# The last half of the out-projection, moved ahead of row tile 3's transposes at a head's end

## The chip, the cores and the metric

The kernel runs on one core of one Trainium2 chip. The metric is the device time of one execution in microseconds, the median of three timed runs. A core has five engines with instruction queues of their own, each working in order: TensorE (PE, with its weight loads shown as PEld), VectorE (DVE), ScalarE (ACT), GpSimd (POOL) and SyncE (SP, which issues DMAs here). They meet only at semaphores.

## The reference

One transformer block on 1024 tokens of width 256, with 16 heads of 128:

```python
xn = _layernorm(x)
q, k, v = (xn @ Wq), (xn @ Wk), (xn @ Wv)              # each to (T, 16, 128)
q, k = rmsnorm(q, q_rms_w), rmsnorm(k, k_rms_w)
scores = einsum('bthd,bshd->bhts', q, k) / sqrt(128) + alibi_bias, causal
attn = softmax(scores)
y = rmsnorm(einsum('bhts,bshd->bhtd', attn, v), subln_w)
x = x + y.reshape(B, T, 16 * 128) @ Wproj + ffn(xn)    # ffn: an fp8 matmul of width 256
```

## The kernel before

Tokens are cut into 8 row tiles of 128. The kernel goes head by head; per head it makes scores, probabilities and the product with v, and projects the normalized y of the head straight into the fp32 sum `acc`. Nearly every product is done as three matmuls on operands that are split in a high and a low part (lines 549 to 551: hi by hi, lo by hi, hi by lo).

A head `h` has eight steps `s`. In step `s` one row tile is handled, in the order 7, 0, 6, 1, 5, 2, 4, 3 (`ORDER`), so that the last step, s = 7, has row tile 3 with four column blocks. One row tile passes through the engines as follows:

- PE writes the scores to PSUM (`score`, into `score_big` or `score_small`).
- DVE adds the bias and takes the row maximum (`mask`, line 1101), writing `probs`.
- ACT takes the exponential in place (`exps`, line 883).
- PE transposes the probabilities, in chunks of up to four 128x128 blocks (`transpose_probs`, line 634), into one of two PSUM banks `pT_ps`.
- ACT copies a chunk as the high part (`probs_hi`, line 891), then DVE subtracts for the low part (`probs_lo`, line 1110).
- PE multiplies by v (`attend`), for row tiles 7, 6, 1, 0 (g = 0) in steps 5 and 6 of the same head, and for 5, 4, 3, 2 (g = 1) in steps 0 and 1 of the next head. The second of these waits until all low parts of the head are there.

Into the same steps the order, which is written out by hand for each engine, weaves work of the neighbours: the q, k, v projection of the next head (`project`, `copy_qkv`, `norm_qk`, `transpose_qk`), and the out-projection of the head before (`project_out(h - 1, ...)`), in four parts of six matmuls of 256 columns: g 0 or 1, half 0 or 1. The last of them, `project_out(h - 1, 1 - par, 1, 1, h)`, goes to the bank `misc`. It waits (`bank_free`) until DVE has read the transposed k of `transpose_qk` 3 from that bank. Its reader is `add_out(h - 1, 1, 1)` on DVE, which stands in step 0 of the following head, behind two `mask` instructions.

What matters at the seam between two heads is the order on each engine. PE: scores of the next head's row tile 7 (1024 columns, `score_big`), then the transposes of row tile 3, the last out-projection half, the scores of row tile 0, one `project`, the first half of `attend` for g = 1, and then the transposes of the next head's row tile 7. ACT: the high part of row tile 3, one `copy_qkv`, the exponential of row tile 7. DVE: the low part of row tile 3, the mask of row tile 7, the mask of row tile 0, `add_out`.

Head 0 has an order of its own without an out-projection. Heads 1 to 14 have the seam described. In head 15 (`last`) the out-projection half already stands ahead of the transposes; after it, only tail work follows. Heads 2 to 13 run in a loop over pairs of heads (`Fori`).

Of the kernel before, what the change touches and what calls it, by code (L numbers as in the profile page):

```python
# [13 lines left out]
def build_block(nc, x, wq, wk, wv, wproj, q_w, k_w, sub_w, ffn_w, ffn_ws, ffn_xs, out):  # L14
# [48 lines left out]
    def misc_done(h, job):  # L63

        if isinstance(h, int) and h < 0:
            return int(job[3]) + 1
        if isinstance(h, int) and h == 0:
            return NPAIR + MISC_FIRST.index(job) + 1
        base = NPAIR + len(MISC_FIRST) + (h - 1) * len(MISC)
        if isinstance(h, int) and h == H - 1:  # L70
            return base + MISC_LAST.index(job) + 1
        if isinstance(h, int) and h == H:
            return base - len(MISC) + len(MISC_LAST) + MISC_TAIL.index(job) + 1
        return base + MISC.index(job) + 1
# [7 lines left out]
    with ctx:  # L82
# [207 lines left out]
        def job_ps(h, job):  # L290
            return {"yT": yT_ps[:, :], "qkv": qkv_ps[:, :], "small": score_small[:, :], "big0": score_big[:, 0:4 * P],
                    "big1": score_big[:, 4 * P:8 * P]}.get(bank_of(h, job), misc[:, :])
# [11 lines left out]
        def is_last(h):  # L304
            return isinstance(h, int) and h == H - 1
# [240 lines left out]
        def _(pe):  # L546
            def product(dst, a_hi, a_lo, b_hi, b_lo, start=True, stop=True):

                pe.matmul(dst, a_hi, b_hi, start=start, stop=False)  # L549
                pe.matmul(dst, a_hi, b_lo, start=False, stop=False)  # L550
                return pe.matmul(dst, a_lo, b_hi, start=False, stop=stop)  # L551

            def bank_free(h, job):

                if isinstance(h, int) and h < 0:
                    return
                tail = isinstance(h, int) and h == H
                jobs = MISC_TAIL if tail else MISC_LAST if is_last(h) else MISC
                if isinstance(h, int) and h == 0:
                    jobs = MISC_FIRST  # L560
                bank = bank_of(h, job)
                if tail and bank in ("small", "big0", "big1"):
                    pe.wait_ge(scores_masked, NT * H)
                    return
                same = [m for m in jobs[:jobs.index(job)] if bank_of(h, m) == bank]
                if job == "proj0a" and not tail:
                    pe.wait_ge(y_picked, 2 * h - 1)
                if job == "qkT1":
                    past(pe, y_picked, 2 * h)
                if tail and bank == "qkv":  # L570
                    pe.wait_ge(y_meaned, 2 * h - 1)
                if same:
                    pe.wait_ge(misc_read, misc_done(h, same[-1]))
                elif bank == "qkv":
                    pe.wait_ge(qkv_read, NT * (min(h + 2, H) if isinstance(h, int) else h + 2))
                elif bank == "yT" and isinstance(h, int) and h == 0:
                    pe.wait_ge(qkv_read, 2 * NT)
                elif bank == "yT":
                    pe.wait_ge(y_split, 2 * h)
                else:  # L580

                    before = "qkT3" if isinstance(h, int) and h <= 1 else "proj1b"
                    pe.wait_ge(misc_read, misc_done(h - 1, before))
# [96 lines left out]
            def project_out(h, par, g, half, now):  # L680
                bank_free(now, f"proj{g}{'ab'[half]}")
                if isinstance(now, int) and now == 1 and (g, half) == (0, 0):
                    pe.wait_ge(w8T_read, 1)
                if half == 0:
                    pe.wait_ge(y_split, 2 * h + g + 1)
                    pe.wait_ge(wp_split, h + 1)
                for r in (2 * half, 2 * half + 1):
                    at = (slice(None), g, slice(r * P, (r + 1) * P))
                    last = product(job_ps(h + 1, f"proj{g}{'ab'[half]}")[:, (r % 2) * C:(r % 2 + 1) * C], yT_hi[at], yT_lo[at],
                                   wp_hi[:, par], wp_lo[:, par])  # L690
                last.then_inc(proj_ready, 1)
# [43 lines left out]
            def transpose_w8():  # L735

                pe.wait_ge(wb_ready, 1)
                pe.wait_ge(misc_read, misc_done(0, "qkT3"))
                for o in range(KT):
                    for i in range(KT):  # L740
                        last = pe.transpose(w8T_ps[:, (i * KT + o) * P:(i * KT + o + 1) * P],
                                            wb[:, o, i * P:(i + 1) * P], ident_b[:, :])
                last.then_inc(w8T_ready, 1)
# [31 lines left out]
            def ffn(h, t):  # L775

                pe.wait_ge(xq_ready, t + 1)
                pe.wait_ge(y_split, 2 * h)
                for kt in range(KT):
                    last = pe.matmul(yT_ps[:, 0:C], xqT[:, kt, :], w8T[:, kt, :], start=kt == 0, stop=kt == KT - 1)  # L780
                last.then_inc(ffn_ready, 1)

            def head(h, par, tile, after):

                first, last = isinstance(h, int) and h == 0, is_last(h)
                if first:
                    first_head()
                    return
                for s in range(NT):
                    if s == 2 and not last:  # L790
                        project(h + 1, 1 - par, 2)
                    if s < NT - 1:
                        score(h, par, s + 1)
                    elif not last:
                        score(h + 1, 1 - par, 0)
                    if s == 0:
                        if not last and not first:
                            project(h + 1, 1 - par, 0)
                        if not first:
                            attend(h - 1, 1 - par, 1, 0)  # L800
                    if s == 1:
                        if not last and not first:
                            project(h + 1, 1 - par, 1)
                        if not first:
                            sum_y(h - 1, 0)
                            attend(h - 1, 1 - par, 1, 1)
                    if s == 3 and tile is not None:
                        ffn(h, tile)
                    if s in (2, 3, 4):
                        if not last and (first and s < 4 or s > 2 and not first):  # L810
                            project(h + 1, 1 - par, 2 * s if first else 2 * s - 2)
                        if s == 4 and not last:
                            transpose_qk(h + 1, 1 - par, 0, h)
                            transpose_qk(h + 1, 1 - par, 1, h)
                        if s < 4 and not first:
                            if s == 3 and tile is not None:
                                pe.wait_ge(ffn_added, tile + 1)
                            if s == 3:
                                sum_y(h - 1, 1)
                            project_out(h - 1, 1 - par, 0, s - 2, h)  # L820
                        if not last and not (first and s == 4):
                            project(h + 1, 1 - par, 2 * s + 1 if first else 2 * s - 1)
                    if s == 5:
                        attend(h, par, 0, 0)
                        if not last:
                            transpose_qk(h + 1, 1 - par, 2, h)
                    if s == 6:
                        if not last:
                            transpose_qk(h + 1, 1 - par, 3, h)
                        attend(h, par, 0, 1)  # L830
                        if not first:
                            project_out(h - 1, 1 - par, 1, 0, h)
                    if s == 7 and last:
                        project_out(h - 1, 1 - par, 1, 1, h)
                    transpose_probs(h, s)
                    if s == 7 and first:
                        transpose_w8()
                    if s == 7 and not first and not last:
                        project_out(h - 1, 1 - par, 1, 1, h)

            over_heads(pe, head)
            project_out(H - 1, 1, 0, 0, H)
            sum_last_y(0)
# [576 lines left out]
```

## Time and profile before

| | us |
|---|---|
| median of three runs | 524.94 (524.57 to 524.97) |
| the profiled execution's own time | 525.56 |
| span of the profiled execution | 523.8 |
| PE busy | 509.9 (97%) |
| PE weight load busy | 465.2 (89%) |
| DVE busy | 433.6 (83%) |
| ACT busy | 377.3 (72%) |
| POOL busy | 349.5 (67%) |
| two heads in the loop | 61.7 |

The span is the time from the first to the last instruction of the profiled execution; 1.76 us of its own time lie outside. Busy time is a share of the span, and a matmul's busy time overlaps the next one's, so PE at 97% says that its queue is hardly ever empty, not that it works at its peak. The period of two heads is read from the transposes of row tile 3 at 207.49 and 269.19.

### The profile page before, as it was taken

The page shows a single profiled execution, that of the slowest core. Times are in us where ns is not written, and L with a number is a line of the kernel's source. Part 1 is how long each engine was busy: PE and PEld are TensorE (multiplying, and loading weights), DVE is VectorE, ACT ScalarE, POOL GpSimd, SP SyncE. Part 2 cuts the span into 40 slices and gives each one's busy share as a digit, 9 for nine tenths or more (in the row PEclk, how much of TensorE's full clock was granted, in tenths as well). Part 3 has the DMA queues.
Part 4 walks back from the last instruction along what each step waited for, and adds up shares of the span by engine and source line. Part 5 has one row for each costly group of instructions (what it writes and reads, how often), then busy time and mean ns, then how long its engine had stood idle before and what let it go on. Part 6 is the DMA issues. An engine that isn't in the chain of part 4 may idle for free. (4 is left out here: it accounts for less than half of the span.)

```text
span 523.8 us, 11974 instructions
## 1 busy us (share of the span) xinstructions
PE 509.9 (97%) x3348; PEld 465.2 (89%) x3348; DVE 433.6 (83%) x1058; ACT 377.3 (72%) x887; POOL 349.5 (67%) x494
## 2 busy tenths in 40 slices
PE   8998999999999999999999999999999999999886
PEld 3987998999999899999989999998999999999775
DVE  5698789888888888888898888889888887988974
ACT  3778686787867768776776968678696767868650
POOL 5687885866858387783858658584885838667121
PEclk9999999999999999999999999999999999999999
DMA  5200101010010101001010000101000000000002
GB/s 155 71 2 12 31 1 41 3 41 1 2 41 0 40 0 40 1 0 40 0 40 0 19 21 0 40 0 40 0 12 28 0 10 0 11 1 1 3 0 81
DMA packets 18615, 10.84 MB, mean 21 GB/s; under 512 B 2208, under 2 KB 18592, under 8 KB 18592
## 3 DMA queue, kind: packets, MB, share of 16 engines
q1 hardware_dynamic: 17600, 10.49, 6.9%
q8 instruction: 11, 0.18, 0.1%
q10 hardware_dynamic: 992, 0.07, 0.1%
q14 instruction: 12, 0.10, 0.1%
HBM read 9.51 MB, written 1.05 MB: 20 GB/s over the span
## 5 line engine op out<-in xcount | busy, mean ns | idle before, releaser
L863 ACT ACTIVATE stage<-qkv_ps 128x384 f32<-128x384 f32 x116 | 57.2, 493 | 88.1 <-PE qkv_ps L551 88.1
L1110 DVE TENSOR_TENSOR pT_lo<-pT_ps,pT_hi 128x384 fp32r<-128x384 f32 (+2 forms) x192 | 100.8, 552 | 11.9 <-ACT pT_hi L891 11.7
L891 ACT ACTIVATE pT_hi<-pT_ps 128x384 fp32r<-128x384 f32 (+2 forms) x192 | 86.8, 486 | 28.8 <-PE pT_ps L634 28.7
L883 ACT ACTIVATE probs<-probs,neg_max 128x256 f32<-128x256 f32 (+7 forms) x128 | 99.1, 776 | 3.2 <-DVE neg_max L1101 2.3
L634 PE MATMUL pT_ps<-ident,probs 128*128 128x128 f32 x576 | 85.9, 276 | 3.9 <-ACT probs L883 2.6
L549 PE MATMUL qkv_ps<-w_hi,xT_hi 128*128 128x384 f32 x240 | 86.9, 362 | 0.0
L551 PE MATMUL qkv_ps<-w_hi,xT_lo 128*128 128x384 f32 x240 | 81.0, 337 | 0.0
L550 PE MATMUL qkv_ps<-w_lo,xT_hi 128*128 128x384 f32 x240 | 80.9, 337 | 0.0
L634 PEld LDWEIGHTS pT_ps<-ident,probs 128*128 128x128 f32 x576 | 66.3, 140 | 16.2 <-issue 5.6
L423 POOL TENSOR_TENSOR qk_r<-qk_ms,minus_half 128x4 f32<-128x4 f32 x64 | 65.0, 1016 | 16.3 <-DVE qk_ms L1077 13.7
L549 PE MATMUL yT_ps<-pT_hi,v_hi 128*128 128x256 f32 (+1 forms) x224 | 73.1, 326 | 0.4 <-DVE pT_lo L1110 0.4
L551 PE MATMUL yT_ps<-pT_hi,v_lo 128*128 128x256 f32 (+1 forms) x224 | 72.0, 322 | 0.0
L550 PE MATMUL yT_ps<-pT_lo,v_hi 128*128 128x256 f32 (+1 forms) x224 | 71.7, 320 | 0.0
L246 POOL TENSOR_TENSOR qk_n<-stage,qk_r 128x512 f32<-128x512 f32 x59 | 61.5, 1042 | 6.4 <-POOL qk_r L423 1.9
L1101 DVE CUSTOM_DVE_ANT_0 probs<-score_big,bias 128x1024 f32<-128x1024 f32 (+1 forms) x64 | 64.9, 1015 | 0.6 <-PE score_big L551 0.6
L1074 DVE TENSOR_REDUCE qk_ms<-squares 128x4 f32<-128x512 f32 x62 | 42.4, 684 | 13.5 <-ACT squares L870 13.5
L549 PE MATMUL score_big<-kT_hi,qT_hi 128*128 128x512 f32 (+2 forms) x128 | 50.2, 392 | 0.3 <-DVE kT_lo L1086 0.3
L442 POOL TENSOR_TENSOR v_lo<-stage,v_hi 128x256 fp32r<-128x256 f32 x60 | 44.4, 739 | 8.7
L549 PEld LDWEIGHTS qkv_ps<-w_hi,xT_hi 128*128 128x128 f32 x240 | 45.5, 190 | 2.8 <-ACT stage L863 2.2
L465 POOL TENSOR_TENSOR y_r<-y_ms,minus_half 128x4 f32<-128x4 f32 x32 | 32.7, 1023 | 21.2 <-DVE y_ms L1139 13.3
L550 PEld LDWEIGHTS qkv_ps<-w_lo,xT_hi 128*128 128x128 f32 x240 | 45.3, 189 | 0.1
L551 PE MATMUL score_big<-kT_hi,qT_lo 128*128 128x512 f32 (+2 forms) x128 | 45.1, 352 | 0.0
(203 smaller groups left out, 1324.2 us busy)
## 6 DMA issues: line engine op xcount, KB each, us to landing
w_raw<-in_wq SPq DMA_DIRECT2D x16, 128.0 KB, 2.3
w_raw<-in_wk SPq DMA_DIRECT2D x16, 128.0 KB, 2.3
w_raw<-in_wv SPq DMA_DIRECT2D x16, 128.0 KB, 2.4
wp_raw<-in_wproj SPq DMA_DIRECT2D x16, 128.0 KB, 2.1
acc<-in_x SPq DMA_DIRECT2D x4, 256.0 KB, 4.9
out<-acc SPq DMA_DIRECT2D x8, 128.0 KB, 1.8
w<-in_ffn_w ACTq DMA_DIRECT2D x1, 64.0 KB, 5.3
q_col<-in_q_w ACTq DMA_DIRECT2D x1, 0.5 KB, 2.9
```

The lines of the kernel that those rows point to most:

```text
L246: eng.tensor_tensor(qk_n[:, k % 2], stage_of(h, k)[:, :, 0:2 * D].rearrange("p t (a d) -> p t a d", d=D), qk_r[:, k % 2, :].rearrange("p ( ...
L423: pool.tensor_tensor(qk_r[:, k % 2, :], qk_ms[:, k % 2, :], minus_half[:, 0:4], ALU.pow).then_inc(qk_r_ready, 1)
L442: pool.tensor_tensor(v_lo[:, par, 2 * k:2 * k + 2, :], v, v_hi[:, par, 2 * k:2 * k + 2, :].bitcast(f32), ALU.subtract).then_inc(v_split, 1)
L549: pe.matmul(dst, a_hi, b_hi, start=start, stop=False)
L550: pe.matmul(dst, a_hi, b_lo, start=False, stop=False)
L551: return pe.matmul(dst, a_lo, b_hi, start=False, stop=stop)
L634: last = pe.transpose(ps[:, (j - a) * P:(j - a + 1) * P], probs[:, s % 2, j * P:(j + 1) * P], ident[:, :])
L863: act.activation(stage_of(h, k // 2)[:, k % 2, :], qkv_bank(h, k)[:, 0:3 * D], ACT.Copy).then_inc(qkv_read, 1)
L883: act.activation(probs[:, s % 2, 0:(i + 1) * P], probs[:, s % 2, 0:(i + 1) * P], ACT.Exp, bias=neg_max[:, par, s:s + 1], scale=-1.0, accum ...
L891: act.activation(pT_hi[g][:, a:b, r * P:(r + 1) * P], pT_ps[(chunk0(h, s) + k) % 2][:, 0:(b - a) * P].rearrange("p (j t) -> p j t", t=P), ...
L1101: dve.tensor_tensor_reduce(out=probs[:, s % 2, 0:w], in0=ps[:, at:at + w], in1=bias[:, par, (NT - 1 - i) * P:(NT - 1 - i) * P + w], scale= ...
L1110: dve.tensor_tensor(pT_lo[g][:, a:b, r * P:(r + 1) * P], pT_ps[(chunk0(h, s) + k) % 2][:, 0:(b - a) * P].rearrange("p (j t) -> p j t", t=P ...
```

## The change

In step 7 the last half of the out-projection is issued in front of `transpose_probs(h, 7)` in all heads, where before it stood behind it in heads 1 to 14. The lines for `first` that go were never reached, since head 0 returns earlier.

```diff
@@ -830,13 +830,9 @@
                         attend(h, par, 0, 1)
                         if not first:
                             project_out(h - 1, 1 - par, 1, 0, h)
-                    if s == 7 and last:
+                    if s == 7:
                         project_out(h - 1, 1 - par, 1, 1, h)
                     transpose_probs(h, s)
-                    if s == 7 and first:
-                        transpose_w8()
-                    if s == 7 and not first and not last:
-                        project_out(h - 1, 1 - par, 1, 1, h)
 
             over_heads(pe, head)
             project_out(H - 1, 1, 0, 0, H)
```

No instruction is added or removed, and only PE's queue changes. PE's queue at the end of a head in the loop, before; `misc<-wp_hi,yT_hi` and its neighbours are the out-projection half, `pT_ps1<-ident,probs` x4 the transposes of row tile 3:

```order
L551 MATMUL score_big<-kT_hi,qT_lo 128x512
L628 REGISTER_ALU
L79 REGISTER_ALU
L634 MATMUL pT_ps1<-ident,probs 128x128 x4
L549 MATMUL misc<-wp_hi,yT_hi 128x256
L550 MATMUL misc<-wp_lo,yT_hi 128x256
L551 MATMUL misc<-wp_hi,yT_lo 128x256
L549 MATMUL misc<-wp_hi,yT_hi 128x256
L550 MATMUL misc<-wp_lo,yT_hi 128x256
L551 MATMUL misc<-wp_hi,yT_lo 128x256
L549 MATMUL score_small<-kT_hi,qT_hi 128x128
```

The same stretch of PE's queue after the change:

```order
L551 MATMUL score_big<-kT_hi,qT_lo 128x512
L549 MATMUL misc<-wp_hi,yT_hi 128x256
L550 MATMUL misc<-wp_lo,yT_hi 128x256
L551 MATMUL misc<-wp_hi,yT_lo 128x256
L549 MATMUL misc<-wp_hi,yT_hi 128x256
L550 MATMUL misc<-wp_lo,yT_hi 128x256
L551 MATMUL misc<-wp_hi,yT_lo 128x256
L628 REGISTER_ALU
L79 REGISTER_ALU
L634 MATMUL pT_ps1<-ident,probs 128x128 x4
L549 MATMUL score_small<-kT_hi,qT_hi 128x128
```

Six matmuls have moved from behind the four transposes to in front of them; the rows ahead and behind are the same.

PE's queue after the change at the last seam, from head 14 to head 15, where no `project` follows the small scores:

```order
L551 MATMUL misc<-wp_hi,yT_lo 128x256
L634 MATMUL pT_ps1<-ident,probs 128x128 x4
L549 MATMUL score_small<-kT_hi,qT_hi 128x128
L550 MATMUL score_small<-kT_lo,qT_hi 128x128
L551 MATMUL score_small<-kT_hi,qT_lo 128x128
L549 MATMUL yT_ps<-pT_hi1,v_hi 128x512
L550 MATMUL yT_ps<-pT_lo1,v_hi 128x512
```

Here three short score matmuls are all that stands between the transposes and `attend` (`yT_ps<-pT_hi1,v_hi`), which waits for their low part; before, the six out-projection matmuls stood there too.

## Rows read from the trace of the kernel before

**Rows 1.** The page: engines; then two stretches (PE, PEld, DVE, ACT, POOL; clock; DMA)

```profile
PE 509.9 (97%) x3348; PEld 465.2 (89%) x3348; DVE 433.6 (83%) x1058; ACT 377.3 (72%) x887; POOL 349.5 (67%) x494
...
243.30:273.90 30.60, 30.60 (x206) 28.52 (x205) 25.90 (x65) 23.23 (x56) 21.67 (x30) 1.00 0.06 17
...
490.00:500.00 10.00, 8.35 (x59) 7.39 (x57) 9.30 (x22) 5.88 (x15) 1.89 (x5) 1.00 0.01 3
```

**Rows 2.** Waits of the whole run: us in total, times, longest

```profile
PEld pT_ps L634 <- DVE pT_lo L1110: 4.7, 13, 0.5
PEld pT_ps L634 <- ACT probs L883: 4.0, 5, 1.4
```

**Rows 3.** Timeline of PE at an odd head's end (start, us, instruction)

```profile
268.65 0.39 PE L550 MATMUL score_big<-kT_lo,qT_hi 128*128 128x512 f32 x1
268.88 0.40 PE L551 MATMUL score_big<-kT_hi,qT_lo 128*128 128x512 f32 x1
269.19 0.66 PE L634 MATMUL pT_ps<-ident,probs 128*128 128x128 f32 x4
...
269.81 0.28 PE L550 MATMUL misc<-wp_lo,yT_hi 128*128 128x256 f32 x1
...
270.40 0.22 PE L549 MATMUL score_small<-kT_hi,qT_hi 128*128 128x128 f32 x1
...
271.80 0.39 PE L549 MATMUL yT_ps<-pT_hi,v_hi 128*128 128x512 f32 x1
...
273.90 1.08 PE L634 MATMUL pT_ps<-ident,probs 128*128 128x128 f32 x8
```

**Rows 4.** Timeline of PE's weight loads there (in brackets: idle before, releaser)

```profile
269.19 0.42 PEld L634 LDWEIGHTS pT_ps<-ident,probs 128*128 128x128 f32 x4 [0.35 <-DVE pT_lo L1110]
```

**Rows 5.** Timelines of ACT and DVE at the same seam

```profile
269.88 0.60 ACT L891 ACTIVATE pT_hi<-pT_ps 128x512 fp32r<-128x512 f32 x1 [0.23 <-PE pT_ps L634]
...
272.53 1.14 ACT L883 ACTIVATE probs<-probs,neg_max 128x1024 f32<-128x1024 f32 x1
273.57 0.19 ACT L883 ACTIVATION_READ_ACCUMULATOR probs<-probs,neg_max 128x1 f32 x1
...
270.51 0.69 DVE L1110 TENSOR_TENSOR pT_lo<-pT_ps,pT_hi 128x512 fp32r<-128x512 f32 x1 [0.23 <-ACT pT_hi L891]
271.12 1.22 DVE L1101 CUSTOM_DVE_ANT_0 probs<-score_big,bias 128x1024 f32<-128x1024 f32 x1
```

**Rows 6.** Timeline of PE, PEld and ACT at the seam of heads 14 and 15

```profile
484.87 0.40 PE L551 MATMUL score_big<-kT_hi,qT_lo 128*128 128x512 f32 x1
...
485.26 0.63 PE L634 MATMUL pT_ps<-ident,probs 128*128 128x128 f32 x4
...
487.30 0.19 PEld L549 LDWEIGHTS yT_ps<-pT_hi,v_hi 128*128 128x128 f32 x1 [0.56 <-DVE pT_lo L1110]
...
488.42 1.15 ACT L883 ACTIVATE probs<-probs,neg_max 128x1024 f32<-128x1024 f32 x1 [1.90 <-DVE neg_max L1101]
...
489.72 0.42 PEld L634 LDWEIGHTS pT_ps<-ident,probs 128*128 128x128 f32 x4 [0.49 <-ACT probs L883]
```

**Rows 7.** Timeline of PE at an even head's end

```profile
238.58 0.66 PE L634 MATMUL pT_ps<-ident,probs 128*128 128x128 f32 x4
...
243.26 1.09 PE L634 MATMUL pT_ps<-ident,probs 128*128 128x128 f32 x8
```

**Rows 8.** Timelines of ACT, DVE, POOL and PE behind the seam

```profile
274.58 1.09 ACT L891 ACTIVATE pT_hi<-pT_ps 128x512 fp32r<-128x512 f32 x2 [0.43 <-PE pT_ps L634]
...
278.57 0.69 DVE L1074 TENSOR_REDUCE qk_ms<-squares 128x4 f32<-128x512 f32 x1 [0.50 <-ACT squares L870]
...
275.96 0.23 POOL L476 TENSOR_TENSOR y_pair<-y_part,y_pair 128x16 fp32r<-128x16 f32 x1
...
277.10 0.18 PE L677 MATMUL misc<-y_pair,quarters 128*128 128x32 f32 x1
```

## The prediction

> **What bounds the kernel now.** I read the page's engine list first, then busy time by stretch, the waits, and last the timelines at a head's end. In a stretch of one head, 243.30 to 273.90, PE is busy for all of 30.60 us, while DVE has 25.90 and ACT 23.23 [rows 1]. So inside the loop the time is PE's queue: a microsecond that PE waits is a microsecond more, and another engine's time counts only where PE waits for it. The reader is to see in the waits how little that is: weight loads of the probability transposes waited 4.7 us for DVE and 4.0 us for ACT in the whole run [rows 2], and those idle times include what a weight load always waits behind a long matmul.
>
> Below, T3 is the group of four transposes of row tile 3 at a head's end, and T7 the eight transposes of the next head's row tile 7. A 512-column matmul starts 0.23 us after the one before (268.65, 268.88). After the last one at 268.88 PE could go on at 269.11; T3 starts at 269.19 [rows 3], and its weight load was released by DVE's low part [rows 4]. The wait that the move could fill is therefore 0.08 us. I count it at 13 of the 14 seams. At the last, heads 14 to 15, PE could go on at 484.87 + 0.23 = 485.10 and goes on at 485.26: 0.16 us [rows 6].
>
> **What T3 releases.** T3 is also the start of a chain. In the seam of rows 5: T3 at 269.19, ACT's high part at 269.88, DVE's low part at 270.51, and right behind it, since DVE works in order, the mask of the next row tile 7 from 271.12 to 272.34; ACT's exponential from 272.53, whose accumulator read ends at 273.76; then T7 at 273.90 [rows 3, 5]. How short this chain can be is seen at the seam of heads 14 and 15, where PE has no projection to fill the time and waits twice: for the low part, until 487.30, and for the exponential, until 489.72 [rows 6]. From T3 at 485.26 that is 2.04 us to `attend` and 4.46 us to T7. In the loop T3 to T7 takes 273.90 - 269.19 = 4.71 us at an odd head's end and 243.26 - 238.58 = 4.68 at an even one's [rows 3, 7], because PE has that much work between them. So the chain has 0.25 and 0.22 us to spare.
>
> **What the change costs.** It removes and adds no instruction and issues no DMA; it moves six matmuls of 256 columns past four transposes, in PE's queue alone. From 269.81 to 270.40 are five such steps, 0.59 us [rows 3], so one is 0.118 and six are 0.71.
> - The moved matmuls find what they need: their operands are those of the half before, and the bank `misc` was last read by DVE for the transposed k, which stands in DVE's queue ahead of the low parts that T3 waited for [rows 4]. So T3's own release says that the bank is free. I cost their wait at nothing, 0.08 at the most.
> - The 0.08 us wait ahead of T3 goes, as 0.71 is more than 0.08.
> - T3 starts at 269.11 + 0.71 = 269.82, so 0.63 us later than before.
> - PE's own work between T3 and T7 shrinks by the same 0.71, from 4.71 to 4.00 and from 4.68 to 3.97. The chain needs 4.46. T7 waits about half a microsecond.
> - `attend`, between them, waits too. Its operands are there 2.04 us after T3, at 271.86, and PE would be there at 271.80 - 0.08 = 271.72. That wait lies inside the one of T7: `attend`'s work of 273.90 - 271.80 = 2.10 us, starting at 271.86, ends at 273.96, and T7 can't start before 269.82 + 4.46 = 274.28.
> - Per odd head's end: 274.28 - 273.90 = +0.38. For an even one: PE is free for T3 at 238.50 by the same 0.08, so T7 is at 238.50 + 0.71 + 4.46 = 243.67, against 243.26: +0.41. I take 0.39 and 0.41, with 0.01 for the seam's own first hop, ACT's start 0.69 us after T3 [rows 3, 5].
> - The last seam: T7 at 485.10 + 0.71 + 4.46 = 490.27 against 489.72: +0.55.
>
> Seams: odd heads 1 to 13 are seven, even heads 2 to 12 six, and head 14. 7 x 0.39 + 6 x 0.41 + 0.55 = 2.73 + 2.46 + 0.55 = 5.7 us.
>
> **Does later work give it back?** A delay of T7 is won back only if PE waited later for something that doesn't move with it. Behind the seam ACT waits for PE again (0.43 us at 274.58), so it moves with T7. DVE is late by 0.63 us where PE is late by 0.38, and its next idle time, 0.50 us at 278.57 for ACT [rows 8], takes up that quarter microsecond. In head 15 PE waits for ACT, but the chain there has started later by the same 0.55. So nothing comes back, and the lag of 0.25 us on DVE is the one thing that could add. The nearest thing that PE takes from DVE is `y_pair` through POOL, ready at 275.96 + 0.23 = 276.19 for the matmul at 277.10 [rows 8]: 0.91 us of margin.
>
> The granted clock was 1.00, the level of 2.4 GHz, also from 490 to 500 us, where PE was busy for 8.35 of 10.00 us [rows 1]. Waits of half a microsecond per head leave it there, and I cost the clock at nothing.
>
> **Bounds.** The two operations at issue appear in the trace, but the wait of T7 in the loop doesn't. From below: if the chain is 0.1 us shorter than at the last seam, each seam costs 0.30, and the sum is 13 x 0.30 + 0.45 = 4.35. From above: if everything that is late on DVE reaches PE, each seam costs the whole shift of T3, 0.63, and the sum is 13 x 0.63 + 0.55 = 8.7. I take 0.40 a seam, as it goes by rows of the same instructions in the same order.
>
> The profiled execution took 525.56 us, 0.62 above the median of 524.94; it would take 531.3. The timed median should be 524.94 + 5.7 = 530.7 us.
>
> A rule of the Trainium skill bears on this (Perfetto Trace Analysis, section Optimization Strategy): find the gaps on the most contended engine, find what each waits for, and make that dependency start sooner or finish faster. Read for its first half alone, it would praise the move: PE is the most contended engine, T3's gap is the only one that repeats at the seam, and the move fills it. By its second half it speaks against it, because T3 is what the next gap depends on, and it is made to start later. The first reading is the first rival below, the second my forecast.
>
> **Rivals.**
> - *The gap is filled and nothing is late.* The move does what it says: T3 never waits, and T7 is on time. Then 13 x 0.08 + 0.16 = 1.2 us are won: 523.7. For it: the wait is there at every seam. Against: it holds only while the chain behind T3 has at least 0.63 us to spare; the trace shows 0.22 to 0.25, and at the last seam none [rows 3, 6, 7].
> - *Only `attend` is late.* If the mask or the exponential weren't bound to T3, PE would lose 271.86 - 271.80 = 0.06 and the slower restart of its first matmul, some 0.1: 13 x 0.16 + 0.55 = 2.6, 527.6. Against: DVE's mask stands behind the low part in one queue, and it started within the low part's end [rows 5].
> - *DVE's lag reaches PE.* DVE is later than PE by 0.24 us after T7, and if a product of DVE gates PE ahead of 278.57, each seam costs 0.63: 524.94 + 8.7 = 533.6. It decides from a margin under 0.24; the nearest margin is 0.91 [rows 8].
> - *No change.* The gain and the loss would have to cancel, a chain of 4.08 us and not 4.46 (0.71 + 4.08 = 4.79, the time from 269.11 to 273.90). No row has it that short.
>
> **Chances.** My forecast, 529.0 to 532.4: 0.80. `attend` only, or a chain shorter than I bound it: 0.07. DVE's lag: 0.07. Gap filled: 0.03. No change: 0.03. The range of 528.6 to 532.8 leaves about 0.15 out. A measurement of this kernel tells about 0.2%, 1 us, from no change. Faster by more: 0.03; within: 0.03; slower by more: 0.94.
>
> **What would show it.** In the profile after: T3's weight load has no wait for DVE's low part at a seam; T7's has one for ACT's exponential, at each of the 14 seams, of some 0.3 us more than it idles behind a 512-column matmul anyway; `attend`'s first matmul has one for DVE's low part; T3 to T7 is 4.46 us at every seam; two heads take 61.7 + 0.8 = 62.5 us; head 15 is as long as before from its T7 on; clock 1.00. The prediction is wrong if T7 shows no wait, if two heads take under 62.1 or over 62.9 us, or if a wait new to PE stands elsewhere in the head.

## The result, and the profile after

The change made the kernel slower: 531.83 us (median of six runs, 531.61 to 533.43) against 525.0 us. The ratio is 1.0121 with a 95% interval of 1.0107 to 1.0135, which is 6.4 us (5.6 to 7.1); the two medians by themselves are 6.8 apart. The forecast was 530.7, 5.7 us slower, in a range of 528.6 to 532.8. The profiled execution took 531.94 us with a span of 529.8, where the one before had 523.8: 6.0 us more.

The page after, its engine list:

```profile
PE 513.6 (97%) x3348; PEld 466.4 (88%) x3348; DVE 435.0 (82%) x1058; ACT 378.3 (71%) x887; POOL 348.6 (66%) x494
```

The same work in 6 us more; the shares of rows 1 hardly move, so they would not have shown the cause. One seam does. PE after the change at the end of the same odd head as in rows 3 (start, us, instruction):

```profile
271.55 0.40 PE L551 MATMUL score_big<-kT_hi,qT_lo 128*128 128x512 f32 x1
271.78 0.28 PE L549 MATMUL misc<-wp_hi,yT_hi 128*128 128x256 f32 x1
...
272.49 0.60 PE L634 MATMUL pT_ps<-ident,probs 128*128 128x128 f32 x4
...
274.14 0.34 PE L551 MATMUL qkv_ps<-w_hi,xT_lo 128*128 128x384 f32 x1
274.68 0.49 PE L549 MATMUL yT_ps<-pT_hi,v_hi 128*128 128x512 f32 x1 [0.20 <-DVE pT_lo L1106]
275.01 0.39 PE L550 MATMUL yT_ps<-pT_lo,v_hi 128*128 128x512 f32 x1
275.25 0.39 PE L551 MATMUL yT_ps<-pT_hi,v_lo 128*128 128x512 f32 x1
...
276.64 0.40 PE L551 MATMUL yT_ps<-pT_hi,v_lo 128*128 128x512 f32 x1
277.00 1.09 PE L634 MATMUL pT_ps<-ident,probs 128*128 128x128 f32 x8
```

The moved matmuls start at 271.78, right when PE is free, and T3 (the four transposes of row tile 3) follows them without a wait. Then come two waits that rows 3 didn't have. `attend` (`yT_ps<-pT_hi,v_hi`) starts at 274.68, where PE could have been at 274.14 + 0.17 = 274.31: 0.37 us. Its first matmul takes 0.33 to the second, not 0.23. T7 (the next head's eight transposes) starts at 277.00 and not at 276.64 + 0.23 = 276.87, 0.13 later; at the even head's end before it, that wait is 0.22 (T7 at 245.94, the matmul before it at 245.49). Together 0.37 + 0.10 + 0.13 = 0.60, less the 0.08 that T3 no longer waits, and some 0.08 in PE's own steps around T3 (its four transposes take 0.36 to the next matmul, where they took 0.41, 269.19 to 269.60). From one T7 to the next the time grew by 0.42.

What PE waits for, on ACT and DVE at the same seam (answering to rows 5, with line numbers 4 lower):

```profile
273.13 0.60 ACT L887 ACTIVATE pT_hi<-pT_ps 128x512 fp32r<-128x512 f32 x1 [0.82 <-PE pT_ps L634]
275.62 1.15 ACT L879 ACTIVATE probs<-probs,neg_max 128x1024 f32<-128x1024 f32 x1 [0.47 <-DVE neg_max L1097]
276.68 0.18 ACT L879 ACTIVATION_READ_ACCUMULATOR probs<-probs,neg_max 128x1 f32 x1
...
273.76 0.69 DVE L1106 TENSOR_TENSOR pT_lo<-pT_ps,pT_hi 128x512 fp32r<-128x512 f32 x1 [0.81 <-ACT pT_hi L887]
274.37 1.21 DVE L1097 CUSTOM_DVE_ANT_0 probs<-score_big,bias 128x1024 f32<-128x1024 f32 x1
```

ACT sat idle for 0.82 us until T3, DVE for 0.81 until ACT; before, both idled 0.23. Counted from when PE was free for T3, the work behind T3 is late by T3's own 0.6 us, and ACT's exponential, which before started behind a copy, now waits for DVE's mask. The waits of the whole run after the change say the same:

```profile
ACT pT_hi L887 <- PE pT_ps L634: 36.5, 66, 2.0
...
DVE pT_lo L1106 <- ACT pT_hi L887: 18.9, 41, 1.1
...
ACT probs L879 <- DVE neg_max L1097: 8.5, 15, 1.9
...
PEld yT_ps L549 <- issue: 5.5, 12, 0.5
```

The exponential waited for the mask twice before the change and 15 times after it. The row for PE's weight loads is new: 12 times `attend` started late inside the loop, put down to issue and not to a releaser.

From the start of T7 in the two traces, seam by seam, the time is handed out like this:

| T7 of head | before | after | later by | this seam |
|---|---|---|---|---|
| 2 (seam 1) | 88.81 | 89.36 | 0.55 | 0.36 and 0.19 from ahead of it |
| 3 | 119.87 | 120.86 | 0.99 | 0.44 |
| 7 | 243.26 | 245.94 | 2.68 | 0.42 on average |
| 13 | 428.36 | 433.53 | 5.17 | 0.42 on average |
| 14 (seam 13) | 459.00 | 464.48 | 5.48 | 0.31 |
| 15 (seam 14) | 489.72 | 495.74 | 6.02 | 0.54 |

The 0.19 us were there before the first seam: PE was free for its T3 at 84.14, where it had been at 83.96. This seam cost less than those inside the loop because its T3 had waited 0.18 us before the change, and not 0.08, so the filled gap gave back more. Behind the last T7 both traces need the same, 523.8 - 489.72 = 34.08 and 529.8 - 495.74 = 34.06 us. So, apart from the 0.19, the difference between these two traces sits at the seams alone, a little over 0.4 us at each in the loop.

### The profile page after: what moved, and what is told of

Read it like the earlier page. It is cut to its first block and busy times, and to the rows that moved or that the text cites. A ratio compares the mean times of both kernels' runs of the same rounds, so it can differ in the third digit from the quotient of the medians.

```text
span 529.8 us, 11974 instructions
## 1 busy us (share of the span) xinstructions
PE 513.6 (97%) x3348; PEld 466.4 (88%) x3348; DVE 435.0 (82%) x1058; ACT 378.3 (71%) x887; POOL 348.6 (66%) x494
## 5 line engine op out<-in xcount | busy, mean ns | idle before, releaser
L549 PE MATMUL yT_ps<-pT_hi,v_hi 128*128 128x256 f32 (+1 forms) x224 | 74.4, 332 | 2.8 <-DVE pT_lo L1106 2.3
L549 PEld LDWEIGHTS yT_ps<-pT_hi,v_hi 128*128 128x128 f32 x224 | 42.2, 189 | 9.2 <-issue 5.5
```

## The experiments

Each is compared with the kernel before, run beside it on the same chip; the measured difference is the ratio's, times some 525 us. "The seam" is the growth of the time of two heads, T7 to T7 inside the loop, halved.

**How many of the six matmuls stand ahead of T3: one, two, three, four.** The out-projection half is issued in two pieces, `n` matmuls ahead of T3 and the rest behind it (shown for one; heads 1 to 14).

```diff
-                    if s == 7 and last:
-                        project_out(h - 1, 1 - par, 1, 1, h)
+                    if s == 7:
+                        last_half(h - 1, 1 - par, h, 0, 6 if last else 1)
                     transpose_probs(h, s)
-                    if s == 7 and not first and not last:
-                        project_out(h - 1, 1 - par, 1, 1, h)
+                    if s == 7 and not last:
+                        last_half(h - 1, 1 - par, h, 1, 6)
```

> Only the first of the six matmuls stands ahead of the four transposes (T3) at the seams of heads 1 to 14, the other five behind. Chain theory: T3 starts 0.12 us after PE is free and not 0.08, the chain from T3 to the next head's eight transposes (T7), 4.50 us in the loop by the trace after, ends before PE gets there (0.12 + 4.50 = 4.62 against 4.71), so only the wait of 0.08 us goes: 13 x 0.08 = 1.0 us faster than before, about 524.0. Rival, the whole shift of T3 reaches PE: 13 x (0.12 - 0.08) = 0.5 slower. Rival, it is the new neighbourhood that costs (transposes behind projection matmuls) and not the shift: about 6 slower, as in the full change.

> Two of the six matmuls stand ahead of T3. Chain theory: T3 at 0.24 after PE is free, T7 at 0.24 + 4.50 = 4.74 against 4.79 before: 13 x -0.05, and +0.08 at the last seam, about 0.6 faster. Rival, whole shift: 13 x 0.16 = 2.1 slower. Rival, neighbourhood: 6 slower.

> Three of the six matmuls stand ahead of T3. Chain theory: T3 at 0.35, T7 at 4.85 against 4.79: 13 x 0.06 + 0.19 = 1.0 slower. Rival, whole shift: 13 x 0.27 + 0.19 = 3.7 slower. Rival, neighbourhood: 6 slower.

> Four of the six matmuls stand ahead of T3. Chain theory: T3 at 0.47, T7 at 4.97 against 4.79: 13 x 0.18 + 0.31 = 2.7 slower. Rival, whole shift: 13 x 0.39 + 0.31 = 5.4 slower. Rival, neighbourhood: 6 slower.

| ahead of T3 | ratio, 95% interval | us | chain theory | whole shift | two heads | the seam |
|---|---|---|---|---|---|---|
| 1 | 0.9975 (0.9966 to 0.9985) | -1.3 | -1.0 | +0.5 | 61.49 | -0.10 |
| 2 | 0.9995 (0.9983 to 1.0007) | -0.3 | -0.6 | +2.1 | 61.60 | -0.05 |
| 3 | 1.0028 (1.0016 to 1.0039) | +1.5 | +1.0 | +3.7 | 61.87 | +0.09 |
| 4 | 1.0069 (1.0053 to 1.0084) | +3.6 | +2.7 | +5.4 | 62.07 | +0.19 |
| 6 (the change) | 1.0121 (1.0107 to 1.0135) | +6.4 | | | 62.55 | +0.43 |

The two heads are those from T7 at 181.17 to 242.66 (one matmul), 181.67 to 243.27, 182.29 to 244.16, 182.58 to 244.65 and 183.39 to 245.94; before, it was 181.56 to 243.26, 61.70.

The curve has the bend that the chain theory asks for. With one matmul, T3's lateness is covered and its wait is won. With two the chain already binds (T3 to T7 is 243.27 - 238.76 = 4.51 us, as with six), and half of the gain is gone; from there on each matmul costs about its own 0.118 us per seam (+0.14, +0.10, and 0.12 each for the last two). The rival by which the whole shift reaches PE is out at all four points, and the one by which the neighbourhood costs is too, since one matmul ahead of T3 already makes the same neighbours. Four matmuls cost 0.9 us more than expected, with an interval of 2.8 to 4.4 us that just misses the expected 2.7; the profiled spans (523.8 before, 526.7) say 2.9.

One matmul ahead of T3 is the best order found: 524.34 us, faster than both kernels. PE at an even head's end of this kernel:

```profile
237.76 0.40 PE L551 MATMUL score_big<-kT_hi,qT_lo 128*128 128x512 f32 x1
238.00 0.28 PE L704 MATMUL misc<-wp_hi,yT_hi 128*128 128x256 f32 x1
238.12 0.61 PE L634 MATMUL pT_ps<-ident,probs 128*128 128x128 f32 x4
238.48 0.36 PE L704 MATMUL misc<-wp_lo,yT_hi 128*128 128x256 f32 x1
...
242.43 0.40 PE L551 MATMUL yT_ps<-pT_hi,v_lo 128*128 128x512 f32 x1
242.66 1.08 PE L634 MATMUL pT_ps<-ident,probs 128*128 128x128 f32 x8
```

T3 comes 0.12 us behind the moved matmul without a wait, T7 0.23 behind the matmul before it, which is the bare step: PE's queue has no hole left here.

**Shorten the chain: the low part of row tile 3 for one block of four.** In both orders, from head 1 on; the low parts of the other three column blocks are left out of the computation.

```diff
                 for k, (a, b) in enumerate(chunks(h, s)):
+                    if s == 7 and not (isinstance(h, int) and h == 0):
+                        b = 1
                     dve.wait_ge(pT_hi_done, CPH * h + chunk0(h, s) + k + 1)
```

> The changed order, but DVE makes the low part of row tile 3 for one of its four column blocks only, from head 1 on; the low parts of the three others are left out. That takes away most of one link of the chain behind T3: 128 columns take 0.29 us in the trace, 512 take 0.69. Chain theory: T3 to T7 falls from 4.50 to 4.10, T7 is at 0.71 + 4.10 = 4.81 against 4.79 before, and at the last seam 4.77 against 4.62: about 0.4 us slower than before in place of 6. Rival, the cost is not in the chain through the low part but in PE's own order or in the high part: 5 to 6 slower.

> The control: the order of before with the same three low parts left out. Chain theory: in the loop PE's own 4.71 us between T3 and T7 bound the seam, not the chain, so the 0.4 us of DVE's work saved per head gives nothing there; at the last seam, where the chain binds, 0.4: 524.5. Rival, DVE's load as such holds the loop back: 14 x 0.4 = 5.6 faster.

Measured: in the changed order 1.0041 (1.0024 to 1.0059), 2.2 us slower than before; in the order of before 0.9993 (0.998 to 1.0006), no change. The control is as expected: 0.4 us less work for DVE at each head gives nothing where PE's own work bounds the seam. In the changed order the same cut gives back 4.2 of 6.4 us, so most of the cost is in the chain through the low part. But 0.4 was expected and 2.2 came. The trace has the reason. DVE, PE and ACT at an even head's end of that kernel:

```profile
241.24 0.29 DVE L1108 TENSOR_TENSOR pT_lo<-pT_ps,pT_hi 128x128 fp32r<-128x128 f32 x1 [0.80 <-ACT pT_hi L887]
241.57 1.23 DVE L1097 CUSTOM_DVE_ANT_0 probs<-score_big,bias 128x1024 f32<-128x1024 f32 x1
...
239.97 0.60 PE L634 MATMUL pT_ps<-ident,probs 128*128 128x128 f32 x4
...
241.82 0.39 PE L549 MATMUL yT_ps<-pT_hi,v_hi 128*128 128x512 f32 x1
...
244.21 0.98 PE L634 MATMUL pT_ps<-ident,probs 128*128 128x128 f32 x7
...
242.84 1.15 ACT L879 ACTIVATE probs<-probs,neg_max 128x1024 f32<-128x1024 f32 x1 [0.19 <-DVE neg_max L1097]
```

The mask starts 0.33 us after the low part's start, where behind the full low part it starts 0.61 after it: the cut is worth 0.28 and not the 0.40 by which the two durations differ. This is so at each seam of the loop, but not at the first and the last, which lie outside it. The last, from head 14 to 15:

```profile
489.16 0.29 DVE L1108 TENSOR_TENSOR pT_lo<-pT_ps,pT_hi 128x128 fp32r<-128x128 f32 x1 [0.81 <-ACT pT_hi L887]
489.38 1.23 DVE L1097 CUSTOM_DVE_ANT_0 probs<-score_big,bias 128x1024 f32<-128x1024 f32 x1
```

There the mask follows after 0.22, the cut is worth 0.39, and T3 to T7 falls from 4.43 us with the change to 491.95 - 487.90 = 4.05. So the short low part as such saves what its duration says, and something in the loop holds the mask back by 0.11. DVE too has counts to compute in the loop, as PE has below; whether that is the 0.11 no run shows.

At the even head's end above, T3 to T7 is 244.21 - 239.97 = 4.24 us. With it the forecast is 0.71 + 4.24 = 4.95 against 4.79 before, 0.16 a seam, 13 x 0.16 + 0.15 = 2.2. The theory stands with the link as measured. `attend` has no wait here (241.82 is 0.18 behind the matmul before it), so at these seams the run also shows the wait through the exponential by itself.

**Take the exponential off the chain: DVE's mask ahead of the low part, with the changed order.**

```diff
                     if s == NT - 1:
                         y_lo(h, 0)
+                        if not last:
+                            mask(h + 1, 1 - par, 0)
                         probs_lo(h, NT - 1)
                     if s < NT - 1:
                         mask(h, par, s + 1)
-                    elif not last:
-                        mask(h + 1, 1 - par, 0)
```

> The changed order, but on DVE the mask of the next head's row tile 7 stands ahead of the low part of row tile 3. The exponential's part of the chain no longer hangs on T3, the low part gets later: DVE is free at 272.94 in the trace after, the mask ends at 274.1, the low part at 274.7 and not 274.45. Chain theory: attend starts 0.25 later than with the change alone, T7 is then set by attend: 13 x 0.25 + 0.2 = 3.5 us slower than the change, about 9.5 slower than before. Rival, only the exponential's wait at T7 counts: back to about 2 slower than before.

Measured: 1.0128 (1.0108 to 1.0148), 6.7 us slower than before and 0.3 slower than the change, where 3.5 were expected; the intervals of the two overlap. My expectation is out, and so is its rival, about 2 slower than before. PE and DVE at an even head's end, and two rows from the odd one behind it:

```profile
241.51 0.60 PE L634 MATMUL pT_ps<-ident,probs 128*128 128x128 f32 x4
...
243.84 0.50 PE L549 MATMUL yT_ps<-pT_hi,v_hi 128*128 128x512 f32 x1 [0.34 <-DVE pT_lo L1106]
...
245.80 0.39 PE L551 MATMUL yT_ps<-pT_hi,v_lo 128*128 128x512 f32 x1
246.03 1.04 PE L634 MATMUL pT_ps<-ident,probs 128*128 128x128 f32 x8
...
243.02 0.69 DVE L1106 TENSOR_TENSOR pT_lo<-pT_ps,pT_hi 128x512 fp32r<-128x512 f32 x1
...
272.54 0.60 PE L634 MATMUL pT_ps<-ident,probs 128*128 128x128 f32 x4
...
277.15 1.04 PE L634 MATMUL pT_ps<-ident,probs 128*128 128x128 f32 x8
```

T7 has no wait any more (246.03 is 0.23 behind 245.80), and `attend` has a longer one. T3 to T7 is 4.52 us at even heads' ends, 0.02 more than with the change (4.50), and 4.61 at odd ones, 0.10 more (4.51). My estimate moved `attend` 0.25 later, and it did come 0.24 later behind T3; but I let all of that count. It overlooked that in the change T7 waited for 0.13 (odd heads) or 0.22 us (even) of its own, which a later `attend` fills first. So two branches leave T3, one through the low part to `attend` and one through the mask and the exponential to T7, and they end within 0.1 to 0.2 us of each other. Taking one away uncovers the other. (T7 of head 15 starts at 496.03 here, 0.29 later than with the change; the profiled span is 1.8 longer, 531.6, and the other 1.5 us lie behind that point, where the granted clock from 510 to 520 us was 0.91 and with the change 1.00.)

**The loop's register instructions.** In the table of seams the seam into head 14 cost 0.31 and those inside the loop 0.42. PE after the change at seam 13, whose second head stands behind the loop, and at seam 14:

```profile
460.06 0.60 PE L634 MATMUL pT_ps<-ident,probs 128*128 128x128 f32 x4
...
464.48 1.09 PE L634 MATMUL pT_ps<-ident,probs 128*128 128x128 f32 x8
...
491.31 0.60 PE L634 MATMUL pT_ps<-ident,probs 128*128 128x128 f32 x4
...
493.32 0.50 PE L549 MATMUL yT_ps<-pT_hi,v_hi 128*128 128x512 f32 x1 [1.13 <-DVE pT_lo L1106]
```

T3 to T7 is 4.42 us at the first; inside the loop it is 277.00 - 272.49 = 4.51. In the loop the counts to wait for are computed, and the wait for `probs_ready` sits on a register instruction of PE's queue, with the transposes behind it; outside, the transpose itself carries it. In PE's queue the two forms read so, first in the loop, then outside:

```order
L79 REGISTER_ALU [waits probs_ready]
L634 MATMUL pT_ps<-ident,probs 128x128 [waits pT_split]
...
L634 MATMUL pT_ps<-ident,probs 128x128 [waits pT_split,probs_ready]
```

Three kernels have heads 2 to 13 written out:

```diff
-            with eng.Fori(1, H // 2 - 1) as pair:
+            for pair in range(1, H // 2 - 1):
```

> The order of before with heads 2 to 13 written out in place of the loop over pairs of heads; the work and its order are the same. A base for the next two runs. If the register instructions of the loop cost only after a wait, PE's seam takes what it takes before, T3 to T7 4.7 us, and the time is that of before within 1 us; if they held PE back everywhere, it is clearly faster.

> The changed order with heads 2 to 13 written out. In the trace after, T3 to T7 takes 4.50 us at the seams inside the loop and 4.42 at the two seams whose second head lies behind it. Theory: the 0.08 are the register instructions of the loop that stand between a wait and the instruction behind it; written out, every seam takes 4.42 to 4.46, so each of the 11 loop seams costs 0.07 less, and the kernel is 0.8 us faster than with the loop, about 5.0 slower than unrolled_before. Rival: the 0.08 is something else that those seams have (the load of work on DVE and POOL in mid-run); then 4.50 stays, and the difference from unrolled_before is 5.8.

> One matmul ahead of T3, with heads 2 to 13 written out. No chain binds there, so by the chain theory it stands 1.0 to 1.5 us below unrolled_before, as move1 stands below before.

Measured: the order of before 0.9995 (0.9986 to 1.0005), 525.96 us; the changed order 1.0095 (1.0075 to 1.0115), 531.49 us; one matmul ahead 0.9975 (0.9961 to 0.9988), 524.81 us. PE, DVE and ACT at an even head's end of the changed order, written out:

```profile
241.09 0.60 PE L634 MATMUL pT_ps<-ident,probs 128*128 128x128 f32 x4
...
243.10 0.50 PE L549 MATMUL yT_ps<-pT_hi,v_hi 128*128 128x512 f32 x1
...
242.36 0.69 DVE L1106 TENSOR_TENSOR pT_lo<-pT_ps,pT_hi 128x512 fp32r<-128x512 f32 x1 [0.81 <-ACT pT_hi L887]
...
244.22 1.15 ACT L879 ACTIVATE probs<-probs,neg_max 128x1024 f32<-128x1024 f32 x1 [0.61 <-DVE neg_max L1097]
245.28 0.19 ACT L879 ACTIVATION_READ_ACCUMULATOR probs<-probs,neg_max 128x1 f32 x1
...
245.51 0.86 PEld L634 LDWEIGHTS pT_ps<-ident,probs 128*128 128x128 f32 x8 [0.49 <-ACT probs L879]
```

T3 to T7 is 4.43 us at this seam, as expected, and the wait is now put down to ACT and no longer to issue. The link can be read by itself: T7 starts 0.05 us after the end of the exponential's accumulator read here (245.28 + 0.19 = 245.47, 245.52), and 0.14 after it in the loop (276.68 + 0.18 = 276.86, 277.00). So the link of 0.08 us goes with the loop's register instructions, and the rival, the load in mid-run, is out. The same is seen at `attend`: 0.05 after the low part's end here (242.36 + 0.69 = 243.05), but 0.23 in the loop at the odd head's end (273.76 + 0.69 = 274.45, 274.68), and 0.13 at an even one. The sum was less well forecast. From T7 of head 2 to T7 of head 13, eleven seams, the changed order takes 343.31 us written out and 344.17 in the loop, 0.08 less a seam; but the order of before gains there too, 339.10 against 339.55, 0.04 a seam. That gain isn't at T3. Rows of the order of before, the first from the loop, the others written out:

```profile
PEld misc L677 <- issue: 2.3, 7, 0.4
...
PEld misc L677 <- issue: 0.2, 1, 0.2
...
238.06 0.40 PE L551 MATMUL score_big<-kT_hi,qT_lo 128*128 128x512 f32 x1
238.45 0.63 PE L634 MATMUL pT_ps<-ident,probs 128*128 128x128 f32 x4
...
243.11 1.04 PE L634 MATMUL pT_ps<-ident,probs 128*128 128x128 f32 x8
```

The `y_pair` matmul of L677 waits seven times in the loop and once written out; this, once in two heads, is where PE gains (behind the T7 at 212.20 it starts 11.03 us later in the loop, and behind the same T7 10.83 us later written out). T3 for its part now waits longer, 238.45 - 238.06 - 0.23 = 0.16 us and not 0.08. Against its own base the changed order then costs 4.21 / 11 = 0.38 a seam and not 0.35, and 5.5 us in all by the medians (5.7 by the spans, 529.4 and 523.7), where 5.0 were expected; by the two ratios it is 5.2. One matmul ahead wins 1.15 us against its base, where 1.0 to 1.5 were expected.

## Why the prediction was right, and where its terms were off

- **PE is the bound, and a shift of T3 counts only by what the chain behind it can't cover.** Shown by the bend behind the first moved matmul, and by the low part's cut, which gives 4.2 us in one order and nothing in the other.
- **T3's wait of 0.08 us goes.** It did; one moved matmul is enough for it, at -0.10 a seam. The wait was counted at 0.08 for 13 seams, but at the first, outside the loop, it was 0.18, and that seam cost 0.36 and not 0.39.
- **The six matmuls take 0.71 us and T3 starts 0.71 after PE is free.** 272.49 - 271.78 = 0.71.
- **The chain from T3 to T7 is 4.46 us.** This was read at the one seam where it bound, the last, outside the loop. Inside the loop it is 4.50 to 4.51, since the register instructions there add 0.08; at the two seams that end outside it is 4.42 and 4.43, in part since ACT follows a T3 that hasn't waited after 0.64 us and not 0.66. The term was 0.04 too small in the loop and 0.04 too large outside. The seams came out at 0.42 for 0.40 in the loop, 0.36 at the first, 0.31 for 0.39 at seam 13 and 0.54 for 0.55 at the last, 5.8 us in the traces beside 5.7 forecast. That the sum is so near is in part luck: these misses have both signs.
- **`attend`'s wait lies inside T7's.** Only just, and the wait was split wrongly. I had 0.14 us for `attend` and the larger part for T7; it was 0.37 for `attend`, 0.10 for its slower restart, and 0.13 for T7. `attend`'s operand was there in time, 274.45 - 272.49 = 1.96 us after T3; but inside the loop PE takes it up 0.23 us later at this seam, where at the last seam of the order before that was 0.05 (low part from 486.56 for 0.69, `attend` at 487.30). And the 0.10 of the slower restart stands in the prediction only under a rival, not in `attend`'s own work of 2.10. The sum didn't feel either because T7 is later still.
- **Nothing is won back or added later in the head.** From the last T7 to the end both take 34.1 us, and two heads grew by 0.85, the two seams' worth. The rival in which DVE's lag reaches PE would have given 8.7.
- **A measured 6.4 us (5.6 to 7.1) beside 5.7 forecast.** The interval holds the forecast, near its lower end; the traces place 5.8 us at seams, and what the timed runs have above that isn't explained. Of the 6.0 in the spans 0.19 lie ahead of the first seam. They are within what one trace differs from another: PE is free for the first T3 at 83.96 in the order of before and at 84.40 with three matmuls moved, in kernels that differ in nothing ahead of it.
- **The rule on gaps.** The Trainium skill's section Optimization Strategy (Perfetto Trace Analysis) asks to make the dependency behind a gap start sooner or finish faster. The trace agrees: T3 started 0.63 us later, and the seam lost 0.4; and a faster link in the chain, the shorter low part, gave back 4.2 of 6.4 us. Filling the gap alone was worth 1.3 us, with one matmul, which shifts T3 by 0.04.

## What to carry to other kernels

Before filling a wait on the bounding engine, follow what the waiting instruction itself releases, to the point where the same engine takes the result back, and compare that chain's length with the engine's own work in between: the difference is how far the instruction may move. Here it was 0.2 us: one matmul of 0.12 won what there was, two won half of it, three already lost. So take a fill about as long as the hole, and not longer than the hole and that difference together. A piece of work need not be moved whole: the four runs issue the transposes between the matmuls of one sum, which goes to another bank.

## What the runs showed of the hardware

- PE restarts slowly behind a wait: the first 512-column matmul of `attend` took 0.33 to 0.34 us to the next, not 0.23, at each seam above where it had waited.
- In the loop, where waits sit on register instructions of PE's queue, T7 started 0.14 us after its release and written out 0.05 (chain of 4.51 against 4.43 us); `attend` 0.13 or 0.23 against 0.05. The runs don't part the wait's place from the instructions being there.
- DVE's 128x128 low part is 0.40 us shorter than the 128x512 one by its duration; by the start of what follows it saved 0.39 at the last seam and 0.28 in the loop.
